# Edge projections of two tiles in one product, and first transfers of the sums and of attention in another order

### Which function is being tuned?

```python
x = x + _L0_gnn_ref(_layernorm(x), src, dst, edge_type_8, basis, comp, loop_weight, bias_param)
x = x + _L0_ffn_ref(_layernorm(x)[None], ...)[0]          # 6 experts, top 2
x = x + _L1_gnn_ref(_layernorm(x), edge_attr_64, edge_weight, edge_index, Wq, bq, ..., We, be, ...)
x = x + _L1_ffn_ref(_layernorm(x)[None], ...)[0]          # 8 experts, top 2

# _L0_gnn_ref
W = jnp.einsum('rb,bio->rio', comp, basis)                # 8 relations from 4 bases
H = jnp.einsum('ni,rio->nro', x, W)
agg = jax.ops.segment_sum(H[src, etypes], dst, num_segments=N_NODES)
out = agg + x @ loop_weight + bias_param

# _L1_gnn_ref, attention over edges (8 heads of DH = 32, ED = 64 edge features)
ep = ef @ We + be
scores = jnp.einsum('ehd,ehd->eh', q[dst], k[src] + ep[:, None, :]) * scale
scores = scores * ew[:, None]
...
out = jax.ops.segment_sum(attn[:, :, None] * v[src], dst, num_segments=n)
```

### Which lines change?

- Edge projections: features of two tiles lie one above the other (2 x 64 partitions), and `we` holds the weights twice on the diagonal (128 x 64, zeros elsewhere), so a group takes two products of 128 x 128 by 128 x 64 in place of four; the copy out of `psE` puts the tiles in order. The ones row goes; the bias `be` is added once to the bias of the keys. The features of a group come in two transfers in place of one.
- The stores of x (`keep_x`) and the loads of the first experts' weights (`weights0`, three beside each tile from tile 10) move from the sums stage to the tables stage.
- In the sums stage the node rows' loads and the masks' stores (`spots_of`) begin at group 17 and are spread over groups 17 to 78; the weights of the projections to q, k and v come at group 17, the small ones at 18, and the wait for them is at the first of these projections.
- In attention, GpSimd's gathers of groups 3 to 8 also wait until VectorE's add of the group three before is done.

The rarely taken second path (when a window is too narrow) is changed to match; it does not run with these inputs, and its hunks are cut here but for one, as are renamings of semaphores.

```diff
@@ -158,6 +158,7 @@
                     sp.dma_start(dst, src).then_inc(loaded, 16)
                 sp.dma_start(g.cols[:, :], d.cols).then_inc(g.vectors_loaded, 16)
                 sp.dma_start(g.rows[:, :], d.rows.to_broadcast([P, NROW])).then_inc(g.vectors_loaded, 16)
+                sp.dma_start(g.be[:, :], d.be.to_broadcast([P, DH])).then_inc(g.vectors_loaded, 16)
                 load_x(sp, d, g, 0)
                 sp.dma_start(g.basis[:, :, :, :], d.basis.rearrange("b (k p) o -> p b k o", p=P)).then_inc(g.basis_loaded, 16)
                 sp.dma_start(g.loopw[:, :, :], d.loopw.rearrange("(k p) o -> p k o", p=P)).then_inc(g.basis_loaded, 16)
@@ -174,6 +175,7 @@
                 t = Tally(chain)
                 nc.vector.memset(ones[:, :], 1.0)
                 nc.vector.memset(g.eps[:, :], EPS)
+                nc.vector.memset(g.we[:, :], 0.0)
                 dve.wait_ge(diag_ready, 1)
                 nc.vector.tensor_scalar(g.ident[:, :], diag[:, :], 0.0, None, ALU.is_equal)
                 nc.vector.tensor_scalar(g.identb[:, :], diag[:, :], 0.0, None, ALU.is_equal)
@@ -388,6 +390,15 @@
 JOINED_FROM = NG // NB + 4
 READY_AFTER = [min(NG // NB * (b + 1) + b + 1, NG - 1) for b in range(NB)]
 NCH = NREL * D // 512
+FIRST_LATER = 10
+TABLES_FROM = READY_AFTER[0] + 1
+
+
+def weights0(d, g):
+    out = [(g.rw1[:, :, :], d.rw1.rearrange("(k p) o -> p k o", p=P)), (g.rw2[:, :], d.rw2), (g.b3[:, :], d.b3)]
+    for e in range(E0):
+        out += [(w_sb[:, e, :, :], w[e].rearrange("(k p) o -> p k o", p=P)) for w_sb, w in ((g.w1, d.w1), (g.w2, d.w2), (g.w3, d.w3))]
+    return out
 DONE_AFTER = [min(NG // NC * (b + 1) + b + 1, NG - 1) for b in range(NC)]
 LATE = (DONE_AFTER[0] + 1) * TP
 
...
@@ -532,7 +543,9 @@
                 nc.vector.scalar_tensor_tensor(out=g.idx0[:, 0:ET], in0=g.srcI[:, 0:ET], scalar=float(NREL), in1=g.typI[:, :],
                                                op0=ALU.mult, op1=ALU.add)
                 norm(0)
-                dve.wait_ge(g.vectors_loaded, 32)
+                dve.wait_ge(g.vectors_loaded, 48)
+                kb = row(g, "qkvb")[:, D:2 * D].rearrange("p (a c) -> p a c", c=DH)
+                nc.vector.tensor_tensor(kb, kb, g.be[:, :].unsqueeze(1).to_broadcast([P, H, DH]), ALU.add)
                 for k in range(DK):
                     c = COL["bias0"][0] + k
                     ins = nc.vector.tensor_copy(biasB[:, k, :], g.cols[:, c:c + 1].to_broadcast([P, P]))
...
@@ -732,6 +745,10 @@
             @block.sync
             def _(sp):
 
+                def keep_x(b):
+                    sp.wait_ge(looped, (b + 1) * BT)
+                    sp.dma_start(d.x1[b * BLK:(b + 1) * BLK, :].rearrange("(t p) c -> p t c", p=P), g.x[:, b * BT:(b + 1) * BT, :]).then_inc(x_kept, 16)
+
                 for b in range(1, NB):
                     load_x(sp, d, g, b)
                 sp.wait_ge(zero_ready, 1)
@@ -741,11 +758,19 @@
                 sp.dma_start(d.o[0:NP, :].rearrange("(t p) c -> p t c", p=P),
                              zero[:, :].unsqueeze(1).to_broadcast([P, NT, H * VW])).then_inc(zeroed, 16)
                 sp.dma_start(d.o[NP:AGGR, :], zero[0:WG, :]).then_inc(zeroed, 16)
+                later = weights0(d, g)
                 for tile in range(NT):
+                    if tile >= FIRST_LATER:
+                        for to, what in later[3 * (tile - FIRST_LATER):3 * (tile - FIRST_LATER) + 3]:
+                            sp.dma_start(to, what).then_inc(g.weights0, 16)
+                    if tile % BT == 0 and tile > 0:
+                        keep_x(tile // BT - 1)
                     sp.wait_ge(h_took_dve, 2 * tile + 2)
                     sp.wait_ge(h_took_act, 2 * tile + 2)
                     sp.dma_start(d.h[tile * P * NREL:(tile + 1) * P * NREL, :].rearrange("(p r) c -> p (r c)", r=NREL),
                                  hs[:, tile % 3, :]).then_inc(h_stored[tile % 3], 16)
+                keep_x(NB - 1)
+                sp.wait_ge(x_kept, 16 * NB)
                 sp.wait_ge(zeroed, 64)
                 for b in range(3):
                     sp.wait_ge(h_stored[b], 16 * (-(-(NT - b) // 3)))
...
@@ -1038,6 +1063,9 @@
 
         def pair(i):
             return (2 * i - 4, 2 * i - 3) if 0 <= 2 * i - 4 < NSG else ()
+
+        def spots_of(i):
+            return range(*(max(0, (k - TABLES_FROM) * NG // (NG - TABLES_FROM)) for k in (i, i + 1)))
 
         def guarded(eng, program):
             if redo:
@@ -1116,7 +1144,8 @@
                 def group(i):
                     if i + 2 < NG and i >= 1:
                         windows_of(i + 2)
-                    spots(i)
+                    for n in spots_of(i):
+                        spots(n)
                     for n in pair(i):
                         repeat(n)
                     for part_of in (take_nodes, borders, cuts):
@@ -1143,7 +1172,8 @@
                 def norm(b):
                     t = Tally(s.norm_chain, b, 3)
                     dve.wait_ge(s.sums_loaded, 16 * (NB if redo else b + 1))
-                    dve.wait_ge(s.x_loaded if redo else s.x_kept, 16 * NB)
+                    if redo:
+                        dve.wait_ge(s.x_loaded, 16 * NB)
                     if b >= 1:
                         dve.wait_ge(s.turned, b)
                     xb = g.x[:, b * BT:(b + 1) * BT, :]
@@ -1393,6 +1423,8 @@
 
                 def project(b, n):
                     bank = psH if b == LAST and n % 2 == 1 else psW
+                    if n == 0 and b == 0 and not redo:
+                        pe.wait_ge(s.later, 64)
                     if n == 0:
                         pe.wait_ge(s.x2T_ready, b + 1)
                     elif b < LAST:
@@ -1440,7 +1472,6 @@
                             pe.wait_ge(s.xn_ready, b + 1)
                             if b == 0 and not redo:
                                 pe.wait_ge(g.weights0, 16 * N_WEIGHTS0)
-                                pe.wait_ge(s.later, 64)
                             if b == 1:
                                 pe.wait_ge(s.acc_ready, 1)
                             if b >= 2:
@@ -1497,15 +1528,10 @@
                                  d.agg[b * BLK:(b + 1) * BLK, :].rearrange("(t p) c -> p t c", p=P)).then_inc(s.sums_loaded, 16)
 
                 def load_beside(i):
-                    if i < NB:
-                        x, there = g.x[:, i * BT:(i + 1) * BT, :], d.x1[i * BLK:(i + 1) * BLK, :].rearrange("(t p) c -> p t c", p=P)
-                        sp.dma_start(there, x).then_inc(s.x_kept, 16)
-                    for to, what in weights0(d, g)[3 * i:3 * i + 3]:
-                        sp.dma_start(to, what).then_inc(g.weights0, 16)
-                    if i == 7:
+                    if i == TABLES_FROM:
                         for j, w in enumerate((d.wq, d.wk, d.wv)):
                             sp.dma_start(g.wqkv[:, :, j * D:(j + 1) * D], w.rearrange("(k p) o -> p k o", p=P)).then_inc(s.later, 16)
-                    if i == 8:
+                    if i == TABLES_FROM + 1:
                         sp.dma_start(d.q3[3 * NP:3 * AGGR, :], g.none[0:WQ, :]).then_inc(s.later, 16)
                         for to, what in small(d, g):
                             sp.dma_start(to, what).then_inc(g.loaded1, 16)
@@ -1544,9 +1570,10 @@
                                 sp.wait_ge(s.sums_loaded, 16 * (READY_AFTER.index(b) + 1))
                             if 1 <= b < NG - 2:
                                 keep_windows(b + 2)
-                            keep_spots(b)
-                            if b + 2 < NG:
-                                load_nodes(b + 2)
+                            for n in spots_of(b):
+                                keep_spots(n)
+                                if n + 2 < NG:
+                                    load_nodes(n + 2)
                             for n in pair(b - 1):
                                 keep_masks(n)
                             load_beside(b)
@@ -1574,23 +1601,15 @@
                             for j, sem in enumerate(sems):
                                 sp.wait_ge(sem, 16 * len(range(j, n, len(sems))))
                         sp.wait_ge(s.grp_stored, 16 * len(CH))
-                        sp.wait_ge(s.x_kept, 16 * NB)
                         sp.wait_ge(s.later, 64)
                 guarded(sp, program)
         m.clear()
         nc.all_engine_barrier()
 
 
-def weights0(d, g):
-    out = [(g.rw1[:, :, :], d.rw1.rearrange("(k p) o -> p k o", p=P)), (g.rw2[:, :], d.rw2), (g.b3[:, :], d.b3)]
-    for e in range(E0):
-        out += [(w_sb[:, e, :, :], w[e].rearrange("(k p) o -> p k o", p=P)) for w_sb, w in ((g.w1, d.w1), (g.w2, d.w2), (g.w3, d.w3))]
-    return out
-
-
 def small(d, g):
-    return ((g.rt[:, :, :], d.rt.rearrange("(k p) o -> p k o", p=P)), (g.mb2[:, :], d.mb2), (g.we[0:ED, :], d.we),
-            (g.we[ED:ED + 1, :], d.be), (g.wo[:, :, :], d.wo.rearrange("(k p) o -> p k o", p=P)))
```

(48 more changed lines are left out.)

### Where does the old version spend its time?

How to read it: one execution, slowest core, us unless ns; L and a number is a source line. 1 busy time by engine, 2 the same in 40 slices (tenths; PEclk the granted TensorE clock), 3 DMA queues, 4 the chain that set the end, 5 groups by cost and what they waited for, 6 DMA issues and landing times.

```text
span 2000.4 us, 22569 instructions
## 1 busy us (share of the span) xinstructions
PE 1688.5 (84%) x6549; PEld 1067.0 (53%) x6549; DVE 963.5 (48%) x2222; ACT 576.0 (29%) x1334; POOL 799.8 (40%) x769
## 2 busy tenths in 40 slices
PE   5899677969989899983587898989999999988865
PEld 2454223534545445552445666666666676766654
DVE  5522342123243333442776667666666667664221
ACT  2111002213222132320223433434343434343331
POOL 1000675677666662001766445444454444410000
PEclk9899678989989899996567899989898998998887
DMA  7233794454554542113888545454444544520000
GB/s 239 103 126 147 230 299 135 118 157 128 141 157 118 167 130 86 38 58 115 249 246 259 154 133 155 131 153 130 138 137 133 156 132 136 144 74 15 18 6 9
DMA packets 185184, 269.98 MB, mean 135 GB/s; under 512 B 26998, under 2 KB 144595, under 8 KB 182483
## 3 DMA queue, kind: packets, MB, share of 16 engines
q1 hardware_dynamic: 141043, 144.71, 23.1%
q0 software_dynamic: 44000, 123.64, 22.0%
HBM read 196.20 MB, written 72.06 MB: 134 GB/s over the span
## 4 chain that ended last, share of the span: by engine, by line
PE 38%; DVE 6%; ACT 3%; issue 2%; DMA 1%; POOL 1%; SPq 1%; POOLq 0%; DVEq 0%
PE att_psR L2250 9%; PE att_psR L2277 7%; PE att_psG L2144 6%; PE att_psR L2226 4%; PE att_psR L2235 4%; PE att_psE L2127 2%; PE att_psQ L2120 1%; PE att_psR L2213 1%; DVE att_stat L1908 1%; POOL att_kv L1766 1%; PE att_psR L2190 1%; PE att_psR L2269 1%; DVE att_n L1919 1%; PE att_psG L2143 1%; ACT att_t L2088 1%
## 5 line engine op out<-in xcount | busy, mean ns | idle before, releaser
L1766 POOL DMA_INDIRECT att_kv<-table_kv,g_srcI x314 | 362.7, 1155 | 541.3 <-PE att_psG L2144 315.1
L1068 POOL DMA_INDIRECT ex_hg<-table_h,z_idx x314 | 313.9, 1000 | 166.7 <-issue 89.8
L2250 PE MATMUL att_psR<-att_t,g_mw 128*128 128x256 f32 x640 | 197.3, 463 | 18.5 <-ACT att_t L2098 18.5
L1363 PE MATMUL ex_psG<-ex_hg,ex_oh 128*42 128x256 f32 x628 | 175.2, 418 | 29.4 <-DMA ex_hg<-table_h,z_idx 12.6
L2144 PE MATMUL att_psG<-att_kv,att_oh 128*42 128x264 f32 x628 | 186.1, 442 | 1.7 <-DVE att_kv L1873 1.7
L2250 PEld LDWEIGHTS att_psR<-att_t,g_mw 128*128 128x128 f32 x640 | 144.7, 233 | 54.2 <-issue 30.3
L705 PE MATMUL tab_psH<-e_u,tab_xT 128*128 128x512 f32 x320 | 146.0, 609 | 8.5 <-DVE e_u L509 8.5
L2277 PE MATMUL att_psR<-g_mw,att_h 128*128 128x256 f32 x640 | 150.5, 384 | 0.0
L1786 DVE TENSOR_TENSOR att_kv<-att_kv,att_epb 128x1024 f32<-128x1024 f32 x79 | 96.3, 1219 | 111.9 <-ACT att_epb L2056 98.4
L1363 PEld LDWEIGHTS ex_psG<-ex_hg,ex_oh 128*42 128x42 f32 x628 | 69.6, 126 | 134.9 <-issue 68.4
L1999 DVE SCALAR_TENSOR_TENSOR att_acc<-att_psR,att_gate,att_acc 128x256 f32<-128x256 f32 x160 | 70.0, 479 | 136.9 <-PE att_psR L2277 136.9
(11 more groups left out here) (305 smaller groups left out, 2442.6 us busy)
## 6 DMA issues: line engine op xcount, KB each, us to landing
table_h<-tab_hs SPq DMA_DIRECT2D x20, 1024.0 KB, 3.9
att_eft<-in_eft SPq DMA_DIRECT2D x79, 128.0 KB
ex_db<-table_dst SPq DMA_DIRECT2D x79, 126.0 KB
table_ohT<-ex_ohT SPq DMA_DIRECT2D x79, 126.0 KB
att_ohT<-table_ohT SPq DMA_DIRECT2D x79, 126.0 KB
table_oh<-ex_oh SPq DMA_DIRECT2D x79, 84.0 KB, 3.8
att_oh<-table_oh SPq DMA_DIRECT2D x79, 84.0 KB
table_x<-e_x SPq DMA_DIRECT2D x10, 512.0 KB, 3.0
```

What stands on the lines that cost most here:

```text
L1068: nc.gpsimd.indirect_dma_start(hg[:, t % RING0, :], None, d.h[:, :], bass.IndirectOffsetOnAxis(ap=g.idx0[:, t:t + 1], axis=0)).then_inc(go ...
L1363: ins = nc.tensor.matmul(psG[0:WG, 0:D], oh[:, i % 3, t % TP, :], hg[:, t % RING0, :], start=(t % TP == 0), stop=last)
L1766: nc.gpsimd.indirect_dma_start(kv[:, t % (RINGC * TP), H:H + 2 * D], None, d.kv[:, :], bass.IndirectOffsetOnAxis(ap=g.srcI[:, t:t + 1], ax ...
L2250: ins = nc.tensor.matmul(out[:, c * CB:(c + 1) * CB], g.mw1[:, e, k, c * P:(c + 1) * P], t3[:, k, :], start=(k == 0), stop=(k == DK - 1))
```

### What were the times without the change?

| | before |
|---|---|
| time, median of 3 (lowest, highest) | 1997.54 us (1994.86, 2002.48) |
| the profiled execution's own time | 2002.48 us, span 2000.4 us |
| busy share PE / PEld / DVE / ACT / POOL | 84 / 53 / 48 / 29 / 40% |
| granted TensorE clock, mean | 0.885 of full |
| DMA, mean | 135 GB/s, 269.98 MB |
| DMA tenths, first 7 slices of 50 us | 7 2 3 3 7 9 4 |
| DMA tenths, slices 19 to 24 (900 to 1200 us) | 3 8 8 8 5 4 (and GB/s 115 249 246 259 154 133) |
| TensorE tenths, slices 18 to 24 (850 to 1200 us) | 8 3 5 8 7 8 9 |

### Faster or slower?

Change in run time: -1.1%.

The changed kernel takes 1974.55 us (median of 12 runs, 1968.23 to 1980.25) against 1997.56 us before (median of 12, 1989.09 to 2002.48): ratio 0.9887, 95% interval 0.9871 to 0.9904, 23 us faster. The profiled pair is further apart than the medians (spans 2000.4 and 1968.9 us, 31.5 us), so sums of differences between these two traces come out 8 us too large.

What follows compares the result with a forecast made beforehand. The prediction took TensorE to bound the kernel after about 1000 us, and gathers to be the floor in the first groups of the sums. Its terms: 1997.5 - 22 - 4 - 8 + 3 = 1966 us, range 1945 to 1986.

Steps and rivals of the forecast that it cites:

- Projections: On the chain of 985 to 1850 us, half of the projections' 38 us goes, plus a little more: 22 us saved.
- Start of attention: Projections of 1.56 us halve in 5.6 us slots, but gathers leave some 0.5 us each for seven slots: 4 us saved.
- First groups of the sums: With 7.5 MB and the node rows out of the way, TensorE follows the gathers more closely: 8 us saved.
- The floor: In the sums, the first seventeen groups' 68 gathers cost GpSimd 87 us from about 207 us, ending at 294 us.
- Tables stage: The moved 7.5 MB is hidden there, but for the last store and the added small load and sum: 3 us back.
- The other side: Moved 7.5 MB stall the table's store buffers 30 us, sums give nothing, lower clock halves projections' gain: 2014 us; slower 0.04.

### Why was the prediction right, and which terms were off?

The forecast was 1966 us in a range of 1945 to 1986, from four terms; measured were 1974.55 us, 23 us faster than 1997.56. The direction and the main cause were right. That the total came within 9 us is in part luck: the gain of 8 us in the sums did not reach the end, and a higher clock, which the sum put at nothing, made the slots of attention cheaper than forecast.

**The main cause is the packed edge projections.** With them alone the kernel took 1969.21 us, ratio 0.987 (0.985 to 0.989), 26 us faster; with all the rest of the change and four products of 65 rows, 2005.24 us, ratio 1.0058 (1.0039 to 1.0077), slower than before. The rest of the change does not carry the gain: by itself it costs 12 us by that ratio, and beside the packing some 3 to 5 us (0.9887 against 0.987, with intervals that overlap).

**Projections, forecast 22 us, measured 26 alone and 34 on top of the moved transfers.** The forecast took half of the 38 us that this line has on the chain that ended last, and a little more. That the halved work would pay was right: a group fell from 0.81 to 0.39 us at full clock, and the chain's share for them from 4.4 to 2.0%. But the sum left out two terms, and they are as large as the one it had. From slot 16 to slot 78, which took 28.5 us less (723.3 and 694.8 us), the projections' busy time fell by 28.5 us; the other 2610 products, the same in both kernels, took 16.6 us less (593.0 and 576.4 us), since TensorE stood at its lower clock, half of full, for 88.3 us in place of 125.5 (half of these 37.2 us is 18.6, of the same size); and TensorE's idle time rose by 16.6 us (65.8 and 82.4 us), 8.8 of them in waits for one copy of VectorE. The last two cancel, so that the total equals the fall of the projections' busy time is chance. At the clock of before these slots would have given some 12 us (28.5 less 16.6, an estimate), less than the forecast. Against the kernel with four products of 65 rows, with its 115.0 us at the lower clock, the other products took 9.9 us less. The clock comes with the packing: over these slots the granted mean was 0.932 to 0.939 in the five traces with packed products and 0.913 to 0.920 in the three with four. Why fewer products bring a higher clock here no run shows.

**Start of attention, forecast 4 us, measured 5.** A slot of 5.6 us there was one loop of add, multiply, queries and projections, and its four gathers cost GpSimd about 5.1 us, so the halved projections could bring only the difference. From the copy of slot 0 to that of slot 16 the changed kernel won 4.6 us, and its chain there runs through gathers. The new wait that holds gathers three groups ahead changes nothing: without it the kernel took 1975.96 us, ratio 0.9891 (0.987 to 0.9912) against 0.9887.

**First groups of the sums, forecast 8 us, measured 8, but none of it reached the end.** This is the step whose mechanism failed. The forecast was that with 7.5 MB and the node rows out of the way TensorE would follow the gathers of the first 17 groups more closely, and that this lead would last. The first half came: from 4.3 us late at the first gather the changed kernel was 3.8 us ahead at group 18. (The floor was put too early: the first gather began at 210.8 us, not at about 207, and the last of the first 68 ended at 297.7 us, not 294.) TensorE's wait of 12.4 us for a copy of VectorE was gone, and SyncE issued the store of group 16 0.5 us after its copy began, against 3.1 us before. Then the changed kernel lost 4.8 us between groups 49 and 50 and 4.4 us between 65 and 66. Spreading 79 masks over 62 groups puts two of them in some groups; the node rows of a mask were requested behind the wait for the block's sums, and VectorE, whose program has that mask ahead of the next normalization, stood idle on them for 14.55 us. The sums were asked for at 549.7 us and SyncE went on from its wait for them at 553.8 us, but the normalization began at 558.5 us. The prediction followed the transfers out of the first groups and did not ask where they went. With the masks handled before that wait the gap of groups 49 to 50 was 18.0 us (17.6 before, 22.4 changed), and the kernel took 1967.99 us, ratio 0.9864 (0.9838 to 0.9889); that the whole kernel is faster for it is likely, but the interval overlaps that of the changed kernel.

**Tables stage, forecast 3 us, measured 4.** The moved 7.5 MB hid behind TensorE, as said: the table's stores followed each other every 7.7 us as before. But 2.8 us came at the head, where with one more small transfer SyncE stood 3.23 us in the issue of the third transfer behind it, against 0.96. The rest lies at the end: from the table's last store to the first gather it was 7.6 us in place of 6.2, with the last store of x in between. With the small transfer behind the others the stage began at 9.8 us (9.4 before, 12.2 changed); with that and the masks first the kernel took 1964.59 us, ratio 0.9846 (0.9823 to 0.987), near the forecast.

**The other side**, 2014 us by a stall of the table's buffers and a lower clock, did not come: the table's stores kept their distance. The granted clock went the other way, from 0.90 to 0.94 of full between 1400 and 1700 us.

What stays open: the packing was worth 26 us alone and 34 us beside the moved transfers. The slots took 803 to 809 us in all five traces with packed products and 835 to 839 in both with four products of 65 rows, so the slots do not explain the difference; it is little more than the intervals allow. Between group 78 and the start of attention the changed kernel took 155.7 us and the one before 153.2; of the other kernels with moved transfers one took 153.6 and the rest 155.1 to 157.0, and no run takes that stretch apart.

### What carries over to other kernels?

Two products on half the rows each can be one on all the rows with the weights twice on the diagonal: here it halved the products and weight loads and, nearly, their time. What that is worth to the kernel has to be added up from three things read over the same work in both traces: the line's own busy time, the time of all other products (which goes with the granted clock) and the engine's idle time. Here the last two cancelled, and neither the line's share of the last chain nor the fall of its busy time would have given the sum for the right reason. When work is moved out of a crowded stretch, look at the in-order queues that it goes to: what stands ahead of it there, above all at the borders where such a queue waits for something long. Before undoing a part for a comparison, keep its shape: 64 rows in place of 65 cost 8 to 12 us here.

### What did the runs show of the hardware?

- **64 rows are slower than 65 between wide products.** A group of four projections took 1.00 us on 64 rows and 0.81 us on 65, with about 0.2 us in which no weights were loaded before its first load (10.2 us for 46 groups, 0.8 us in all with 65 rows); the kernels took 2017.58 and 2005.24 us. The Trainium skill, TensorEngine Tiling (Array Packing), section Key Properties, says that changing the tiling mode drains the engine; the trace agrees, if the 64-row product is taken as such a change.
- **A weight load's time does not go by its rows.** 65 x 128 took 192 ns and 128 x 128 took 192 ns in the median, 64 x 128 188 ns. The Trainium skill, TensorE: Matmul & The Clock Gate, section LDWEIGHTS (loading the stationary operand), says so, and the trace agrees. So two loads on 128 rows in place of four on 65 halve the time.
- **The clock was higher with fewer products.** From slot 16 to 78 the granted clock was at its lower level (half of full) for 84.3 to 94.7 us in the five traces with packed projections, and for 115.0 to 125.5 us in the three with four products. The mean over a whole execution was 0.891 to 0.903 in 33 executions with packed projections and 0.885 to 0.895 in 35 with four.
- **One more small broadcast transfer at the head lengthens a later issue on its queue.** In the six traces that have it ahead of the node rows, the issue of the loop weights took 2.67 to 4.22 us; in the two without it, 0.96 and 1.35 us.
